# A transformer layer on eight cores: the feed-forward stage rebuilt around one stream of weight pieces

## The edit

The feed-forward stage is rewritten; before it only the store of the quantized weights changes (one DMA for four, into 1 MB pieces). Separate tiles hold the two quantized operands (`q1fm`, `q2fm`), with own staging tiles. The up matmuls run the columns 0 to 5 as before and then columns 6 and 7 tile by tile. VectorE evicts with relu and row maximum in one operation; ScalarE squares in place, and evicts the down results. `q2_quant(t)` follows the eviction of column 7 of its tile; `q1_prep` of the next block's tiles is placed behind the down columns 0, 1 and 2. The rounding is done in single precision without the second path on ScalarE. Eight PSUM banks are used in turn. Weights come in 1 MB pieces through GpSimd's queue into six slots; transposes, loads of `x2` and stores of the result are on SyncE's queue.

```diff
+NSL = 6
+SLW = 8 * 512
+F1_ORDER = [(j, t) for j in range(6) for t in range(4)] + [(j, t) for t in range(4) for j in (6, 7)]
...
 # SyncE's queue
+        for b in range(4):
             for t in range(4):
+                n = 4 * b + t
+                for hf in range(2):
+                    e.wait_ge(q2_done[hf], n + 1)
+                    if b >= 1:
+                        e.wait_ge(dn_mm, 16 * b)
+                    e.dma_start_transpose(
...
+                        in_=qt[hf][:].rearrange("p (c f) -> p c f", f=128)).then_inc(q2_tr[hf], 16)
...
+            if b < 3:
+                for t in range(4):
+                    n = 4 * (b + 1) + t
+                    q1_transpose(n)
+                    if n + 2 < NT:
+                        x2in_load(n + 2)
...
 # GpSimd's queue: before (one of four) and after; then the weight pieces
-                e.dma_start(out=dst, in_=tq_bf[:, j * 512:(j + 1) * 512]).then_inc(wq_spilled[u % 2], 16)
+            e.dma_start(out=dst.rearrange("j p n -> p j n"),
+                        in_=tq_bf[:].rearrange("p (j n) -> p j n", n=512)).then_inc(wq_spilled[u % 2], 16)
...
+        def slice_free(i):
+            b, k = divmod(i, 32)
+            if k < 16 and k % 2 == 0:
+                e.wait_ge(wst_free, 20 * b + k // 2 + 1)
+            elif k < 16:
+                e.wait_ge(up_mm, 32 * b + f1_seq(k // 2, 3) + 1)
+            elif k % 4 < 3:
+                e.wait_ge(wst_free, 20 * b + 8 + 3 * ((k - 16) // 4) + k % 4 + 1)
+            else:
+                e.wait_ge(dn_mm, 16 * b + 4 * ((k - 16) // 4) + 4)
+
+        for i in range(4 * 32):
+            b, k = divmod(i, 32)
+            src = tup_sp[k // 2, k % 2] if k < 16 else tdn_sp[(k - 16) // 4, (k - 16) % 4]
+            if i >= NSL:
+                slice_free(i - NSL)
+            e.dma_start(out=wst[:, (i % NSL) * SLW:(i % NSL + 1) * SLW], in_=src).then_inc(wst_ld[i % NSL], 16)
...
 # VectorE
+        def q1_prep(n):
...
+            e.wait_ge(x2in_ld[n % 2], 16 * (n // 2 + 1))
+            for gi in range(4):
+                e.bn_stats(out=st3[:, gi * 6:(gi + 1) * 6], in_=xa[:, gi * 512:(gi + 1) * 512])
+            e.drain()
+            e.bn_aggr(out=mv3q[:], in_=st3[:]).then_inc(x3_stats, 1)
+            e.drain()
+            e.wait_ge(x3_rs, n + 1)
+            e.tensor_scalar(out=yq[:], in0=xa[:], scalar1=mv3q[:, 0:1], scalar2=rs3q[:],
+                            op0=ALU.subtract, op1=ALU.mult)
+            e.drain()
+            e.tensor_reduce(out=m1[:], in_=yq[:], axis=AX, op=ALU.max, apply_absolute_value=True)
...
+            e.tensor_scalar(out=yq[:], in0=yq[:], scalar1=sc1[:], scalar2=M32, op0=ALU.mult, op1=ALU.add)
+            e.drain()
+            if n >= 1:
+                e.wait_ge(q1_tr, 16 * n)
+            e.tensor_scalar(out=q1st[:], in0=yq[:], scalar1=M32, scalar2=None,
+                            op0=ALU.subtract).then_inc(q1_done, 1)
...
+        def q2_quant(b, t):
...
+            for hf in range(2):
+                ha = hb[:, t * I + hf * D:t * I + (hf + 1) * D]
+                e.wait_ge(h_sq[hf], n + 1)
+                e.tensor_scalar(out=ha, in0=ha, scalar1=s2e[:, t:t + 1], scalar2=M32, op0=ALU.mult, op1=ALU.add)
                 e.drain()
+                if n >= 1:
+                    e.wait_ge(q2_tr[hf], 16 * n)
+                e.tensor_scalar(out=qt[hf][:], in0=ha, scalar1=M32, scalar2=None,
+                                op0=ALU.subtract).then_inc(q2_done[hf], 1)
...
+            for i, (j, t) in enumerate(F1_ORDER):
+                gu = 48 * b + i
+                e.wait_ge(up_mm, 32 * b + i + 1)
+                if b >= 1 and j == 0:
+                    e.wait_ge(out_st[t], 16 * b)
+                e.tensor_scalar(out=hb[:, t * I + j * 512:t * I + (j + 1) * 512], in0=BANK[gu % 8],
+                                scalar1=0.0, scalar2=0.0, op0=ALU.max, op1=ALU.max,
+                                accum_out=hm[:, t * 8 + j:t * 8 + j + 1]).then_inc(h_evac, 1)
+                if j == 7:
+                    q2_quant(b, t)
...
+                    e.wait_ge(o2_evac, 16 * b + 4 * r + t + 1)
+                    e.bn_stats(out=st4[:, t * 24 + r * 6:t * 24 + (r + 1) * 6],
+                               in_=hb[:, t * I + r * 512:t * I + (r + 1) * 512])
...
+                if b < 3 and r < 3:
+                    q1_prep(4 * (b + 1) + r)
+                    if r == 2:
+                        q1_prep(4 * (b + 1) + 3)
...
 # ScalarE
+                ha = hb[:, t * I:t * I + 4 * 512]
+                e.activation(out=ha, in_=ha, func=ACT.Square, bias=0.0, scale=1.0).then_inc(h_sq[0], 1)
...
+                    e.activation(out=hb[:, t * I + r * 512:t * I + (r + 1) * 512], in_=BANK[gu % 8],
+                                 func=ACT.Identity, bias=0.0, scale=f2[:, t:t + 1]).then_inc(o2_evac, 1)
...
 # TensorE
+                    for c in range(IC):
+                        si = 32 * b + 16 + 4 * r + c // 8
+                        if t == 0 and c % 8 == 0:
+                            wait_slice(si)
+                        if r == 0 and c % 16 == 0:
+                            e.wait_ge(q2_tr[c // 16], 16 * (4 * b + t + 1))
+                        mm = e.matmul(BANK[gu % 8], q2fm[:, c * 512 + t * 128:c * 512 + (t + 1) * 128],
+                                      wslice(si, c % 8), start=(c == 0), stop=(c == IC - 1))
```

More of the change, by code:

```diff
@@ L97, in build_core @@
     S2 = [PSA[:, 0:1024], PSA[:, 1024:2048]]
+    BANK = ([PSA[:, i * 512:(i + 1) * 512] for i in range(4)]
+            + [PSB[:, i * 512:(i + 1) * 512] for i in range(4)])
     ph_y1 = contextlib.ExitStack()
@@ L144, in build_core @@
     ph4 = contextlib.ExitStack()
[L145 to L153, removed]
-    rs4 = sbuf("rs4", [128, 4], F32, ph4)
[L155 to L164, removed]
+    hb = sbuf("hb", [128, 4 * I], F32, ph4)
+    q2fm = sbuf("q2fm", [128, IC * 512], BF16, ph4)
+    q1fm = sbuf("q1fm", [128, DC * 512], BF16, ph4)
+    wst = sbuf("wst", [128, NSL * SLW], BF16, ph4)
+    qt = [sbuf(f"qt{i}", [128, D], BF16, ph4) for i in range(2)]
+    x2in = [sbuf(f"x2in{i}", [128, D], BF16, ph4) for i in range(2)]
+    xres = [sbuf(f"xres{i}", [128, D], BF16, ph4) for i in range(2)]
+    yq = sbuf("yq", [128, D], F32, ph4)
+    q1st = sbuf("q1st", [128, D], BF16, ph4)
+    st3 = sbuf("st3", [128, 24], F32, ph4)
+    mv3q = sbuf("mv3q", [128, 2], F32, ph4)
+    rs3q = sbuf("rs3q", [128, 1], F32, ph4)
+    m1 = sbuf("m1", [128, 1], F32, ph4)
+    inv1 = sbuf("inv1", [128, 1], F32, ph4)
+    sc1 = sbuf("sc1", [128, 1], F32, ph4)
+    a1 = sbuf("a1", [128, 1], F32, ph4)
+    a2f = sbuf("a2f", [128, 8], F32, ph4)
+    hm = sbuf("hm", [128, 32], F32, ph4)
+    hmx = sbuf("hmx", [128, 4], F32, ph4)
+    tA = sbuf("tA", [128, 4], F32, ph4)
+    tB = sbuf("tB", [128, 4], F32, ph4)
+    f2 = sbuf("f2", [128, 4], F32, ph4)
+    s2e = sbuf("s2e", [128, 4], F32, ph4)
+    st4 = sbuf("st4", [128, 4 * 24], F32, ph4)
+    mv4 = sbuf("mv4", [128, 8], F32, ph4)
+    rs4 = sbuf("rs4", [128, 4], F32, ph4)
     ph4.close()
@@ L222, in build_core @@
     x2_spilled = [sem(f"x2_spilled{i}") for i in range(2)]
[L224 to L230, removed]
+    wst_ld = [sem(f"wst_ld{i}") for i in range(NSL)]
+    wst_free = sem("wst_free")
+    x2in_ld = [sem(f"x2in_ld{i}") for i in range(2)]
+    x3_stats = sem("x3_stats")
+    x3_rs = sem("x3_rs")
     q1_done = sem("q1_done")
-    fm_tr = sem("fm_tr")
+    q1_tr = sem("q1_tr")
     up_mm = sem("up_mm")
     h_evac = sem("h_evac")
[L235 to L238, removed]
+    h_sq = [sem(f"h_sq{i}") for i in range(2)]
+    q2_done = [sem(f"q2_done{i}") for i in range(2)]
+    q2_tr = [sem(f"q2_tr{i}") for i in range(2)]
     dn_mm = sem("dn_mm")
@@ L242, in build_core, with f1_seq @@
     ln4_rs = sem("ln4_rs")
+    xres_ld = [sem(f"xres_ld{i}") for i in range(2)]
     fin_done = sem("fin_done")
     out_st = [sem(f"out_st{t}") for t in range(4)]
+    def f1_seq(j, t):
+        return F1_ORDER.index((j, t))
     def su_before(hq):
@@ L285, in sync_prog @@
         e.wait_ge(o_evac, H * NQB)
-        e.wait_ge(wq_spilled[0], 16 * 4 * (NWQ // 2))
-        e.wait_ge(wq_spilled[1], 16 * 4 * (NWQ // 2))
+        e.wait_ge(wq_spilled[0], 16 * (NWQ // 2))
+        e.wait_ge(wq_spilled[1], 16 * (NWQ // 2))
         e.wait_ge(wo_cast, 16 * DC)
@@ L296, in sync_prog @@
         e.wait_ge(x2_spilled[1], 16 * (NT // 2))
[L298 to L318, removed]
-            for t in range(4):
[L320 to L326, removed]
-            for t in range(4):
[L328 to L351, removed]
@@ new lines, in x2in_load, with q1_transpose @@
+        def x2in_load(n):
+            if n >= 2:
+                e.wait_ge(q1_done, n - 1)
+            e.dma_start(out=x2in[n % 2][:], in_=x2_sp[n * 128:(n + 1) * 128, :]).then_inc(x2in_ld[n % 2], 16)
+        def q1_transpose(n):
+            b, t = divmod(n, 4)
+            e.wait_ge(q1_done, n + 1)
+            if b >= 1:
+                e.wait_ge(up_mm, 32 * b)
```

(206 more changed lines are left out.)

194 lines of the change are left out of this document (2 added, 192 removed).

## The program it belongs to

```
x = x + LN(attention(LN(x)))          # 16 heads, causal; 2048 x 2048 weights
x = x + LN(ffn(LN(x)))

def ffn(x):                           # I = 4096
    h = bitlinear(x, w_up)            # 2048 -> 4096
    h = square(relu(h))
    return bitlinear(h, w_down)       # 4096 -> 2048

def bitlinear(x, w):
    scale = 127 / max(|x| over a row);   xq = round(x * scale) / scale
    s = mean(|w|);                       wq = clip(round(w / s), -1, 1) * s
    return xq @ wq.T
```

## Baseline

| | |
|---|---|
| time, median of 3 runs | 5550.95 us (5530.5 to 5602.55) |
| profiled execution, its own time | 5531.48 us |
| its span, slowest core (core 5) | 5529.9 us |
| spans of the eight cores | 5453.9 to 5529.9 us |
| granted TensorE clock, mean of each core | 0.804 to 0.811 |
| busy, share of the span: PE, DVE, ACT, POOL | 51%, 34%, 15%, 7% |
| chain that ended last | PE 41%, DVE 16%, DMA 14%, ACT 14% |
| up matmuls (L1030): busy; idle before | 481.9 us; 343.3 us, all behind `qfm_ar<-qtile` |
| down matmuls (L1052): busy; idle before | 509.6 us; 255.0 us, 209.8 of it behind `qfm_ar<-qtile` |
| data moved, mean over the span | 85 GB/s |

### Its profile

One profiled execution on the slowest core, in us unless ns is written; L12 is line 12 of the kernel. 1 busy time (PEld: TensorE's weight loads), 2 busy tenths in 40 slices (PEclk: granted clock), 3 DMA queues, 4 the chain that ended last, 5 costly groups with the idle time before them and its releaser, 6 DMA issues.

```text
span 5529.9 us, 33206 instructions; the slowest of 8 cores (5453.9 to 5529.9 us)
## 1 busy us (share of the span) xinstructions
PE 2845.8 (51%) x10388; PEld 1087.3 (20%) x10388; DVE 1887.8 (34%) x2752; ACT 824.6 (15%) x929; POOL 379.2 (7%) x715
## 2 busy tenths in 40 slices
PE   0000174555844457555566445268476387377367
PEld 0000031111311112111122111023132133133123
DVE  1136213222132221322212222235663662762662
ACT  1100000222102221022220222200111211210220
POOL 0001110000010001100010100100000000000000
PEclk9999986677867878677787778679788698688688
DMA  5667731111121111211121111321343444434443
GB/s 99 99 183 258 166 46 41 42 41 48 31 65 38 39 47 44 61 42 38 39 52 24 55 48 38 128 111 61 114 118 104 132 122 107 137 107 129 131 113 114
DMA packets 358542, 472.05 MB, mean 85 GB/s; under 512 B 161505, under 2 KB 317153, under 8 KB 337633
## 3 DMA queue, kind: packets, MB, share of 16 engines
q0 software_dynamic: 69088, 251.73, 16.3%
q1 hardware_dynamic: 289282, 218.19, 14.5%
HBM read 385.91 MB, written 83.89 MB: 85 GB/s over the span
## 4 chain that ended last, share of the span: by engine, by line
PE 41%; DVE 16%; DMA 14%; ACT 14%; issue 6%; DVEq 4%; SPq 3%; POOL 1%; ACTq 1%; POOLq 0%
PE psB L1030 7%; ACT pt L836 7%; PE psB L1052 4%; PE psB L920 4%; PE psB L932 4%; PE psB L950 4%; DMA xt<-x 3%; PE psB L982 3%; DMA qfm_ar<-qtile 3%; PE psB L939 2%; PE psB L1009 2%; PE psA L972 2%; PE psA L974 2%; PE psB L986 2%; DMA wch<-wdnt 2%
## 5 line engine op out<-in xcount | busy, mean ns | idle before, releaser
L1030 PE MATMUL psB<-wsl_f,qfm_ar 128*128 128x512 bf16 x2048 | 481.9, 401 | 343.3 <-DMA qfm_ar<-qtile 343.3
L1052 PE MATMUL psB<-wsl_f,qfm_ar 128*128 128x512 bf16 x2048 | 509.6, 416 | 255.0 <-DMA qfm_ar<-qtile 209.8
L836 ACT ACTIVATE pt<-psA,negC 128x1024 bf16<-128x1024 f32 x320 | 356.7, 1115 | 712.5 <-PE psA L974 709.5
L982 PE MATMUL psB<-pt,ones_bf 128*128 128x512 bf16 x320 | 145.6, 455 | 599.0 <-DVEq L611 326.9
L1030 PEld LDWEIGHTS psB<-wsl_f,qfm_ar 128*128 128x128 bf16 x2048 | 208.0, 102 | 617.1 <-issue 400.8
L1052 PEld LDWEIGHTS psB<-wsl_f,qfm_ar 128*128 128x128 bf16 x2048 | 213.3, 105 | 551.3 <-issue 352.7
L900 PE MATMUL psB<-smallA,ones_f 128*1 128x4 f32 x2 | 0.2, 166 | 617.7 <-DVEq L516 617.7
L608 DVE TENSOR_TENSOR pt<-pt,strip 128x512 bf16<-128x512 bf16 x256 | 97.3, 421 | 629.0 <-ACT pt L836 629.0
L950 PE MATMUL psB<-y_fm,wsl 128*128 128x512 bf16 x1024 | 283.1, 439 | 5.6 <-DVEq L575 5.6
L957 PE MATMUL psB<-sq_t,ones_f 128*128 128x512 f32 x128 | 92.7, 815 | 348.9 <-DVE sq_t L590 348.9
L1009 PE MATMUL psB<-wo_bf,y_fm 128*128 128x512 bf16 x1024 | 237.4, 393 | 53.5 <-DVE at_f L640 46.4
(11 more groups left out here) (158 smaller groups left out, 3399.2 us busy)
## 6 DMA issues: line engine op xcount, KB each, us to landing
wsl_f<-tup_sp SPq DMA_DIRECT2D x512, 128.0 KB, 2.8
wsl_f<-tdn_sp SPq DMA_DIRECT2D x512, 128.0 KB, 2.8
wch<-wupt POOLq DMA_DIRECT2D x16, 2048.0 KB, 8.9
wch<-wdnt POOLq DMA_DIRECT2D x32, 1024.0 KB, 5.5
wqch<-wupt POOLq DMA_DIRECT2D x32, 1024.0 KB, 5.7
wqch<-wdnt POOLq DMA_DIRECT2D x32, 1024.0 KB, 5.5
xt<-x SPq DMA_DIRECT2D x16, 1024.0 KB, 12.1
tup_sp<-tq_bf POOLq DMA_DIRECT2D x128, 128.0 KB, 2.2
```

Source lines behind the costliest of these rows:

```text
L836: e.activation(out=p_t[sb][:], in_=S2[sb], func=ACT.Exp, bias=negC[:], scale=1.0).then_inc(exp_done, 1)
L982: e.matmul(PS[5], ones_bf[:, :], p_t[sb][:, 0:512], start=(u == 0), stop=False)
L1030: mm = e.matmul(PS[4 + m % 4], q1fm[:, c * 512 + t * 128:c * 512 + (t + 1) * 128], wsl_f[:, (j % 3) * SLOT + c * 512:(j % 3) * SLOT + (c + ...
L1052: mm = e.matmul(PS[4 + m % 4], q2fm[:, c * 512 + t * 128:c * 512 + (t + 1) * 128], wsl_f[:, s * SLOT + (c % 16) * 512:s * SLOT + (c % 16 + ...
```

## Measured

New time over old: 0.8966, so faster.

The changed kernel takes 4974.18 us (median of 4 runs, 4955.3 to 5048.53) against 5576.75 us for the kernel before over its now four runs (5530.5 to 5656.72). The ratio is 0.8966, 95% interval 0.8903 to 0.9029: 10% faster. The ratio leaves out runs in which the cores of one die ran longer at a lower granted clock (in the run of 5048.53 us four cores had 0.818 to 0.827, the others 0.839 to 0.847), so it stands for about 573 us, from 5541 to 4968, and not for the 603 us between the two medians.

The account below looks back on a forecast made before the run. TensorE was taken to set the pace of the feed-forward stage while being made to wait; 492 us saved in blocks 1 to 3 plus 95 us in block 0 is 587 us off 5551: 4965 us, range 4900 to 5090.

Parts of the forecast that it names:

- moving the quantization under matmuls: Feed-forward stage: the 170 us per 397 us block of idle time and slow matmuls after it moves under matmuls.
- The sum: Feed-forward stage: blocks 1 to 3 save 492 us, block 0 95 us, together 587 us off 5551, giving 4965 us.
- Blocks of 233 us: Feed-forward blocks of 512 rows: about 233 us instead of 397, so blocks 1 to 3 save 164 us each.
- 5 to 8 us of leftover waits: Each feed-forward block: waits allowed on top of the 227 us its 1024 matmuls need at full pace.
- The first block: Block 0 quantizes its four tiles in the open; saves only down-matmul waits and some VectorE work, an estimated 95 us.
- The last two weight columns run tile by tile: Up matmuls: this order lets three of four tiles be quantized while TensorE goes on; no separate size given.
- 132 us of VectorE work per block: Feed-forward block: 64 passes of 512 at 0.75 us and 40 of 2048 at about 2.1 us, fitting in 227 us.
- The rate of 205 GB/s: Feed-forward transfers: the data rate must rise from 126 GB/s to about 205 GB/s over a shorter block.
- the milder risk: Feed-forward weights: pieces come late; held to the old rate they would leave about 5480 us; no chance of its own.
- The way to a slower kernel: Unbroken matmuls on eight cores lower the clock: block 453 us, kernel near 5750 us; chance of slower 0.02.

## Review

### Why the prediction was right

The time was predicted at 4965 us and came out at 4974 us. The cause is the one forecast: TensorE no longer waits for quantized tiles. Those waits were 553 us of the feed-forward stage and are 93 us now, 53 of them at the start of the first block, which has nothing to hide under.

The prediction put this down to moving the quantization under matmuls. That step was too narrow. The vector work also became shorter (445 against 841 us of VectorE in the stage), and runs that cross the two show that each does much of the other's work. With the old order put back and the short work kept, the kernel took 5050 us, only 76 us more than with both. With the new order kept and the old length put back by extra passes, it took 5151 us, 177 us more. With both put back it took 5364 us, 390 us more, where the two costs alone add to 253. The stage alone, median of eight cores, says the same: 85, 184 and 405 us more than 1040. The waits for tiles follow: 93 us with both, 185 in the old order, 271 with the old length, 486 with neither. Of the two, length is the larger: it is worth 177 us under the new order and 314 us under the old one.

Within the order, the two moves pull opposite ways. Quantizing the next block only after the last down column cost 115 us (110 in the stage); running all up columns in order cost nothing and made the stage 22 us shorter. What the new order brings lies in the first move.

Without both, 5364 us are left against 5533 us for the kernel before, run beside it. These 169 us lie with what all these kernels kept from the change: separate transposed and staging tiles, eight banks, the weights on another queue. By the profiles the stage is 161 us shorter there: 67 us less waiting for tiles, 45 us less for weights, 40 us less busy time for the same matmuls, and 9 us less tail. Which of the three changes brings which part was not tested. The split is also rough because the extra passes do not copy the old work exactly (906 us of VectorE against 841, and without the old second path on ScalarE).

The sum held term by term less well than as a whole, and a hit within 9 us is partly luck:

- Blocks of 233 us were forecast, 227 us of matmuls and 5 to 8 us of leftover waits. The matmuls took the 227 us, but the waits were 25, 20 and 29 us: this is the mis-sized term. The three later blocks took 252, 247 and 256 us and saved 435 us together instead of 492. The first block saved 103 us where 95 were forecast, and the tail 9 us where nothing was counted. That makes 547 us by the two slowest cores against 587 forecast (566 us by the median core). The times differ by 573 us; of the 26 us that the stage does not explain, the profiles show 14 as an earlier start of the stage (3907 against 3921 us), which the prediction did not count.
- The leftover comes from weight loads in flight together with the transposes. At the end of the up matmuls four weight pieces of 1 MB are issued within 6 us, and the transpose behind them takes up to 30 us where 4.5 is usual. The timeline of that place in the changed kernel (start, length, engine, line) shows the four loads on GpSimd's queue, and VectorE held for 23.64 us until the transpose before has freed its staging tile:

```profile
4321.75 0.53 POOL L479 DMA_DIRECT2D wst<-tdn_sp  x1 [21.92 <-PE psB L1020]
...
4323.48 0.53 POOL L479 DMA_DIRECT2D wst<-tdn_sp  x1 [1.20 <-PE psB L1020]
...
4325.38 0.53 POOL L479 DMA_DIRECT2D wst<-tdn_sp  x1 [1.37 <-PE psB L1020]
...
4326.94 1.46 POOL L479 DMA_DIRECT2D wst<-tdn_sp  x1 [1.03 <-PE psB L1020]
...
4351.92 1.23 DVE L734 TENSOR_SCALAR qt<-hb 128x2048 bf16<-128x2048 f32 x1 [23.64 <-DMA q2fm<-qt]
```

  The wait for the fourth tile of the next block comes from a second burst of this kind: the four pieces freed by the last down column are replaced by loads issued from 4198.65 to 4203.83 us, and the transpose issued at 4198.28 us took 24.9 us. With all weight loads but the first six left out, no transpose took over 6.0 us, the waits for weights and for the fourth tile went away, and the stage took 958 instead of 1040 us. The Trainium skill, page "DMA: Bandwidth & Descriptors", section "Issuing engines are not separate DMA queues", says that transfers started by the scalar, sync or gpsimd engine end up on the same 16 DMA engines and interleave there. The trace agrees: another queue for the weights did not keep the transposes (SyncE's queue) from taking 30 us there and 24.9 us at the turn of the block.
- "The last two weight columns run tile by tile" was counted as a gain. It is none: with all columns in order the kernel took 4940 us, no slower. Tile by tile, the four slots of these columns come free together at the end, and that is the burst above; in order they come free one column after the other, and the waits for weights fell from 43.3 to 1.4 us while those for the second quantization rose from 3.9 to 21.8 us.
- The forecast of 132 us of VectorE work per block was too high; it is 108.5 us. Its 2.1 us for a pass of 2048 was read from a ScalarE row; on VectorE these passes took 1.2 to 2.3 us. The rate of 205 GB/s came out at 194 GB/s in a block, and the milder risk, weights held to the old rate of 126 GB/s, did not happen.
- The way to a slower kernel, a granted clock that falls to its lower level under unbroken matmuls, did not happen either: the clock rose from 0.79 to 0.93 of full speed over the stage, and the same matmuls took 77 us less busy time. Matmuls run slowly right behind a gap (the first 16 of a block took 5.0 to 6.5 us in the profiles before and after wherever they followed a gap, against 3.5 us in an unbroken run), and most gaps are gone.

### What to carry to other kernels

Before reordering a stage so that a chain lies under matmuls, ask what the chain costs when it is shortened in place: here neither took 5364 us, the shorter chain in the old order 5050 us, the long chain in the new order 5151 us, and both together 4974 us. The new order brought 213 us while the chain was long and 76 us once it was short: the second of two such changes brings far less than it would alone. When large loads and small latency-bound transfers share the DMA engines, look at when the slots of the loads come free: an order of compute that frees four at once issues them as a burst in front of the small ones. Waits that stay the same in sum can have a new place and cause: the 45.1 us for weights were waits of 3.4 to 4.6 us at the start of the later down columns, and 40 of the 43.3 us now fall in the first down column, behind the burst.

### What the runs showed of the hardware

A granted clock of 0.81 of full speed, between the two levels of 1.2 and 2.4 GHz, appeared for some 170 us on two of the eight cores (0 and 1) in the run with the weights loaded once, in matmuls without any gap: 344 in 90 us on core 1, 0.262 us each, against 0.215 us at 1.00, where that core had run the 152 us before. Cores 2 and 3 had 1.00 in the same stretch, and from 4400 to 4600 us all eight cores had 1.00, under the same matmuls. In the same run cores 0, 1, 4 and 5 ran the output projection, which the edit does not touch, partly at that pace (64 matmuls in 16.96 us against 13.97). The Trainium skill, page "TensorE: Matmul & The Clock Gate", section "Seeing it yourself", describes a peak-current limit that takes a whole die to 13/16 of the clock (81.2%) once three of its cores run dense matmuls, and holds it while the load lasts. The size agrees (0.81); the extent does not in this profile, where neighbours kept 1.00 and the clock came back under the same load. By that rule the changed kernel's 4096 matmuls would have taken about 0.262 us each instead of 0.216, some 190 us more (an estimate from these two paces); in its profile the blocks ran at 0.94 to 0.98 on the eight cores. What sets off the lower clock stays open.
